# Two layers of cross-attention and dense mixture-of-experts on 8 cores: bank sets by pair, one transposition of maxima per attention, shifts by GpSimd's queue, new orders

**Trace summary.** The page is one execution under the profiler, slowest core; times in us unless marked ns, Lnnn a source line. Parts: engine busy times, 40 slices in busy tenths (PEclk is TensorE's granted clock), DMA queues, the critical chain, the costliest instruction groups (busy, mean ns, idle before and its releaser), DMA issues.

```text
span 101.7 us, 2908 instructions; the slowest of 8 cores (100.4 to 101.7 us)
## 1 busy us (share of the span) xinstructions
PE 96.7 (95%) x1104; PEld 88.7 (87%) x1104; DVE 63.0 (62%) x211; ACT 50.9 (50%) x150; POOL 10.6 (10%) x21
## 2 busy tenths in 40 slices
PE   5998999899999999999999999989999999999990
PEld 3795788689899999999998999879989999999990
DVE  5649718579858467649984777799516656513131
ACT  0533184332872645164206842854899566565640
POOL 7600200200000200020000020800000206000000
PEclk9999999999999999999999999999999999999999
DMA  1999999999999300000000000000000000000100
GB/s 39 199 242 289 316 327 327 330 305 311 345 340 329 127 3 3 6 0 0 0 6 0 0 0 10 0 0 0 0 6 0 0 6 0 0 0 3 32 0 26
DMA packets 3503, 9.99 MB, mean 98 GB/s; under 512 B 401, under 2 KB 1185, under 8 KB 3490
## 3 DMA queue, kind: packets, MB, share of 16 engines
q1 hardware_dynamic: 3328, 9.60, 30.2%
q10 hardware_dynamic: 162, 0.21, 0.8%
HBM read 9.68 MB, written 0.13 MB: 96 GB/s over the span
## 4 chain that ended last, share of the span: by engine, by line
PE 89%; DVE 4%; POOL 2%; issue 2%; DVEq 0%
PE banks L555 28%; PE banks L548 27%; PE banks L369 6%; PE banks L478 4%; PE banks L493 3%; PE banks L516 3%; PE banks L505 3%; PE banks L461 2%; POOL expd L339 2%; PE banks L485 1%; DVE max_cols L787 1%; DVE q_tile L749 1%; PE banks L378 1%; PE banks L525 1%; PE banks L415 1%
## 5 line engine op out<-in xcount | busy, mean ns | idle before, releaser
L650 ACT ACTIVATE hidden<-banks,late_sb 128x128 f32<-128x128 f32 x102 | 30.1, 368 | 25.8 <-PE banks L548 25.6
L548 PE MATMUL banks<-xt,w_sb 128*128 128x128 f32 x256 | 36.7, 280 | 0.0
L555 PE MATMUL banks<-w_sb,hidden 128*128 128x128 f32 x256 | 35.0, 277 | 0.0
L548 PEld LDWEIGHTS banks<-xt,w_sb 128*128 128x128 f32 x256 | 32.3, 191 | 1.3 <-issue 0.4
L555 PEld LDWEIGHTS banks<-w_sb,hidden 128*128 128x128 f32 x256 | 31.6, 192 | 0.4 <-issue 0.2
L335 POOL TENSOR_TENSOR rstd<-var_eps,minus_half 128x1 f32<-128x1 f32 x8 | 4.4, 550 | 71.3 <-DVE var_eps L723 71.3
L928 DVE SCALAR_TENSOR_TENSOR ctx_sb<-banks,gates_wide,ctx_sb 128x128 f32<-128x128 f32 x16 | 5.6, 349 | 9.0 <-PE banks L555 8.8
L912 DVE TENSOR_SCALAR hidden<-banks,late_sb 128x128 f32<-128x128 f32 x26 | 7.9, 345 | 2.9 <-PE banks L548 2.6
L618 ACT ACTIVATE probs<-banks 128x512 f32<-128x512 f32 x12 | 6.2, 602 | 4.3 <-PE banks L493 4.3
L369 PE MATMUL banks<-warm 128*128 128x256 bf16 x38 | 7.3, 337 | 1.1 <-DVE warm L943 1.1
L928 DVE SCALAR_TENSOR_TENSOR early_sb<-banks,gates_wide,early_sb 128x128 f32<-128x128 f32 x16 | 5.5, 347 | 4.1 <-PE banks L555 4.1
(11 more groups left out here) (113 smaller groups left out, 108.7 us busy)
## 6 DMA issues: line engine op xcount, KB each, us to landing
w_sb<-experts SPq DMA_DIRECT2D x16, 512.0 KB, 14.7
attn_w_sb<-attn_w SPq DMA_DIRECT2D x1, 384.0 KB, 6.2
late_sb<-late SPq DMA_DIRECT2D x1, 272.0 KB, 5.9
ctx_sb<-ctx_w ACTq DMA_DIRECT2D x1, 192.0 KB, 2.8
second_sb<-second SPq DMA_DIRECT2D x1, 192.0 KB, 2.9
ctx_sb<-ctx_w SPq DMA_DIRECT2D x1, 128.0 KB, 4.9
early_sb<-early SPq DMA_DIRECT2D x1, 72.0 KB, 2.6
out<-early_sb SPq DMA_DIRECT2D x1, 64.0 KB, 3.1
```

The costliest lines, as they stand in the source:

```text
L548: last = pe.matmul(bank_of(piece)[:, columns(n)], w_sb[:, layer, e, columns(2 * half + n)], xt2[:, b, :], start=True, stop=True)
L555: last = pe.matmul(y_of(layer, b, e), hidden_of(layer, b, e)[:, c, :], w_sb[:, layer, e, FF + c * P:FF + (c + 1) * P], start=c == 0, stop= ...
L650: ins = act.activation(hidden_of(layer, b, e)[:, c, :], bank_of(piece)[:, columns(n)], (ACT.Relu, ACT.Gelu)[layer], bias=late_sb[:, C_B1 + ...
```

**Timings so far.**

| what | value |
|---|---|
| median of 3 runs | 104.0 us (103.49 to 105.32) |
| profiled execution, its own time | 103.49 us |
| its span on the slowest core | 101.7 us (cores: 100.4 to 101.7) |
| TensorE busy | 96.7 us, 95% of the span, 1104 products |
| VectorE busy | 63.0 us, 62%, 211 instructions |
| ScalarE busy | 50.9 us, 50%, 150 instructions |
| GpSimd busy | 10.6 us, 10%, 21 instructions |
| DMA | 9.99 MB, nearly all in the first 34 us |
| chain that ended last | 89% TensorE, 4% VectorE, 2% GpSimd |

**Computes.**

```python
def attention(q, k, v, tau, delta):            # q is the normalised x, k = v = ctx
    qh, kh, vh = heads(q @ Wq.T + bq), heads(k @ Wk.T + bk), heads(v @ Wv.T + bv)   # 16 heads of 8
    scores = einsum('blhe,bshe->bhls', qh, kh) * tau + delta      # one shift a key token
    a = softmax(scores / sqrt(8))
    return einsum('bhls,bshd->blhd', a, vh).reshape(B, L, 128) @ Wo.T + bo

def experts(x):                                # layer 0: ReLU, layer 1: GELU (erf) and a softmax over all gates
    h = act(einsum('td,edf->etf', x, W1) + b1)                    # 8 experts, 128 -> 512
    return sum_e gate[t, e] * (h[e] @ W2[e] + b2[e])              # gate: the top two of 8

for layer in (0, 1):                           # x (16, 128, 128), ctx (16, 128, 128)
    x = x + attention(layernorm(x), ctx, ctx, tau, delta)
    x = x + experts(layernorm(x))
```

**Change tried.** Five things change. In the first attention the scores of head groups 0 and 1 go to banks 4 to 7 and those of groups 2 and 3 to banks 0 to 3, and VectorE takes the maxima of a pair of groups in one reduction. In the three later attentions VectorE reduces one bank at a time, into a tile in which the four groups of a quadrant lie in the same 32 columns, so that a single transposition turns all of them; four instructions then add the turned rows to the queries, each with a column mask that keeps its own group's row. Batch 1's first keys are computed without line products; two DMAs on GpSimd's queue write their shift rows, and batch 1's scores wait for them. The fills within the program go, except one, and those at the start are 16 + 1. The orders of all engines are new, and some evacuations move between ScalarE and VectorE.

```diff
@@ -25,8 +25,11 @@
 HEAD_OF = tuple(0 if j < HG - 1 else 1 for j in range(HG))
 SHIFT_ROWS = (HROWS - HD, 0)
 MAX_ROWS = (HROWS - HD + 1, 1)
+TURNED_ROWS = tuple(HROWS - 1 - 3 * j for j in range(HG))
+ONE_ROWS = tuple(frozenset((MAX_ROWS[place], *(TURNED_ROWS[j] for j in range(HG) if HEAD_OF[j] == place))) for place in range(2))
 MAX_W = (HG - 1) * P + MAX_ROWS[0] - MAX_ROWS[1] + P
 FIRST = (0, 0)
+FIRST_MAXIMA = 2
 EXPERTS = 8
...
@@ -41,7 +44,8 @@
 E_X, E_TAU = 0, P
 E_MASK = E_TAU + NB
 E_ONE = E_MASK + HG
-E_BQ = E_ONE + HG
+E_TURNED = E_ONE + HG
+E_BQ = E_TURNED + HG
 E_KB = E_BQ + LAYERS
 N_EARLY = E_KB + 2 * LAYERS
 
@@ -74,22 +78,21 @@
 
 
 ORDER = """
-fill:15,3,0 fill:2,6,1 key0:0 xT1:0,0 v0:0 fill:2,5,2 q:0,0,1 q:0,0,0 fill:4,7,3 fA:1 fA:0 fA:3 fA:2 v0:1 fill:3,3,4 fT:0 fT:1 fBq:0
-fB:0,0 fB:0,1 fB:1,0 fS:0,0 fS:0,1 fS:0,2 fS:0,3 xT1:0,1 fS:1,0 fS:1,1 fS:1,2 fS:1,3 fill:2,7,5 q:0,1,0 key0:1 fill:1,5,6 wo:0,0
-fill:8,5,7 A:0,1 fill:1,6,8 xT2:0,0 value:1 H:0,0,0,0 key1:0 H:0,0,0,1 H:0,0,5,0 mT:0,1,0 lg:0,0 mT:0,1,1 H:0,0,5,1 H:0,0,1,0
-B:0,1,0 H:0,0,4,0 Y:0,0,0,0 H:0,0,4,1 Y:0,0,0,1 H:0,0,2,0 D:0,1,0 D:0,1,1 D:0,1,2 D:0,1,3 O:0,1,0 O:0,1,1 O:0,1,2 O:0,1,3 H:0,0,3,0
-H:0,0,1,1 wo:0,1 Y:0,0,1,0 H:0,0,6,0 H:0,0,2,1 Y:0,0,1,1 Y:0,0,2,0 H:0,0,7,0 gT:0,0 H:0,0,3,1 xT2:0,1 Y:0,0,2,1 Y:0,0,3,0 lg:0,1
...
+fill:16,3,0 v0:0 fill:1,7,1 xT1:0,0 key0:0 q:0,0,1 q:0,0,0 v0:1 key0:1 fA:1 fA:0 fA:3 fA:2 fBq:0 fT:0 fT:1 fB:0,0 fB:0,1 fB:1,0
+fS:0,0 fS:0,1 fS:0,2 fS:0,3 fS:1,0 fS:1,1 fS:1,2 fS:1,3 xT1:0,1 q:0,1,0 wo:0,0 value:1 A:0,1 xT2:0,0 lg:0,0 H:0,0,0,0 H:0,0,0,1
+key1:0 H:0,0,5,0 mT:0,1 Y:0,0,0,0 H:0,0,5,1 H:0,0,1,0 B:0,1,0 H:0,0,4,0 H:0,0,4,1 Y:0,0,1,0 Y:0,0,0,1 H:0,0,2,0 H:0,0,1,1 D:0,1,0
+D:0,1,1 D:0,1,2 D:0,1,3 O:0,1,0 O:0,1,1 O:0,1,2 O:0,1,3 Y:0,0,1,1 H:0,0,2,1 wo:0,1 H:0,0,3,0 Y:0,0,2,0 H:0,0,3,1 gT:0,0 Y:0,0,2,1
+H:0,0,6,0 Y:0,0,3,0 Y:0,0,4,0 Y:0,0,4,1 xT2:0,1 Y:0,0,3,1 H:0,0,6,1 lg:0,1 H:0,0,7,0 gb:0,0 Y:0,0,5,0 H:0,0,7,1 H:0,1,0,0 Y:0,0,5,1
+Y:0,0,6,0 Y:0,0,6,1 Y:0,0,7,0 Y:0,0,7,1 H:0,1,1,0 H:0,1,0,1 Y:0,1,0,0 gT:0,1 H:0,1,2,0 H:0,1,2,1 Y:0,1,0,1 xT1:1,0 H:0,1,4,0
...
@@ -100,17 +103,20 @@
 
     kind, at = piece[0], piece[1:]
     if kind == "key0":
-        return (7,)
+        return (0,) if at[0] else (7,)
     if kind == "key1":
         return (7,)
     if kind == "value":
         return (6,)
     if kind == "v0":
-        return (1,) if at[0] else (0,)
+        return (3,)
     if kind == "fill":
         return ()
+    if kind in ("xT1", "q") and at[:2] == FIRST:
+        return (at[2] + 1 if kind == "q" else 0,)
     if kind == "fA":
-        return tuple(range(4)) if at[0] % 2 else tuple(range(4, 8))
+        half, second_one = divmod(at[0], 2)
+        return () if not second_one else tuple(range(4)) if half else tuple(range(4, 8))
     if kind == "fB" and at[0]:
         return tuple(range(4))
     if kind == "fB":
@@ -126,7 +132,9 @@
         return tuple(range(first, first + 4))
     if kind == "B":
         return ()
-    if kind in ("q", "mT", "H"):
+    if kind == "mT":
+        return (first,)
+    if kind in ("q", "H"):
         return (first + at[-1] + (kind == "q"),)
     if kind in ("O", "D"):
         return () if at[2] else (first + (kind == "D"),)
@@ -138,7 +146,7 @@
 def reader_of(piece, n):
 
     kind, at = piece[0], piece[1:]
-    if kind == "fA" or kind == "A":
+    if kind == "fA":
         return banks_of(piece)[0]
     if kind in ("fBq", "fB"):
         return n - n % 2
@@ -150,6 +158,8 @@
     kind, at = piece[0], piece[1:]
     if kind == "fBq":
         return True
+    if kind == "fA":
+        return at[0] % 2 == 1
     if kind == "fS":
         return at[1] != HG - 1
     if kind in ("O", "D"):
...
@@ -213,7 +224,8 @@
         var_eps, rstd, minus_half = (sb(n, [P, NB]) for n in ("var_eps", "rstd", "minus_half"))
         xn, xt, xt2 = sb("xn", [P, NB, P]), sb("xt", [P, NB, P]), sb("xt2", [P, NB, P])
         k_tile, q_tile, q_max = sb("k_tile", [P, LAYERS, 2, T]), sb("q_tile", [P, NB, HG, P]), sb("q_max", [P, NB, HG, P])
-        max_cols, max_t = sb("max_cols", [P, NB, MAX_W]), sb("max_t", [P, 2, P])
+        max_cols, max_t = sb("max_cols", [P, MAX_W]), sb("max_t", [P, 2, P])
+        max_wide = sb("max_wide", [P, NB, P])
         v_sb = sb("v_sb", [P, LAYERS, NB, HG * V_STEP])
         probs = sb("probs", [P, NB, HG, UNITS * P])
         den_w = sb("den_w", [P, HG * (VW + HD)])
@@ -235,6 +247,7 @@
         in_early, in_second, in_lines = sem("in_early"), sem("in_second"), sem("in_lines")
         in_ctx = [sem(f"in_ctx{b}") for b in range(NB)]
         in_late, in_attn_w, in_b2, in_shift = sem("in_late"), sem("in_attn_w"), sem("in_b2"), sem("in_shift")
+        in_first_shift = sem("in_first_shift")
         in_expert = [[sem(f"in_expert{layer}_{e}") for e in range(EXPERTS)] for layer in range(LAYERS)]
         out_done = sem("out_done")
         line_zeros = sem("line_zeros")
@@ -285,10 +298,10 @@
                 return second_sb[:, S_VALUE:S_VALUE + P]
             return attn_w_sb[:, columns(ATTN_W.index((layer, name)))]
 
-        def max_slice(b, j):
+        def max_slice(j):
 
             at = j * P + MAX_ROWS[0] - MAX_ROWS[HEAD_OF[j]]
-            return max_cols[:, b, at:at + P]
+            return max_cols[:, at:at + P]
 
         def hidden_of(layer, b, e):
             return hidden[:, turn_of(layer, b, e) % HIDDEN, :, :]
@@ -338,6 +351,12 @@
                 pool.wait_ge(shifted_ready[b], 2)
                 pool.tensor_tensor(expd[:, b, :], euler[:, :], shifted[:, b, :], ALU.pow).then_inc(exp_ready[b], 1)
 
+            def first_shift_rows():
+                pool.wait_ge(*read_out(("key0", 1)))
+                for place in range(2):
+                    pool.dma_start(k_tile[SHIFT_ROWS[place]:P:HROWS, 0, place, tokens(1)],
+                                   lines[0:1, L_DELTA + P:L_DELTA + 2 * P].broadcast_to([HG, P])).then_inc(in_first_shift, 16)
+
             pool.memset(ones_sb[:, :], 1.0).then_inc(pool_step, 1)
             pool.memset(euler[:, :], float(np.e)).then_inc(pool_step, 1)
             pool.memset(minus_half[:, :], -0.5)
@@ -349,9 +368,9 @@
             pool.wait_ge(pool_step, 3)
             pool.memset(den_w[:, :].rearrange("p (u z) -> p u z", u=HG)[:, :, 0:HD], 1.0).then_inc(den_w_ready, 1)
 
-            inverse_deviation(0, 0, 0); inverse_deviation(0, 0, 1); inverse_deviation(0, 1, 0); inverse_deviation(0, 1, 1)
-            inverse_deviation(1, 0, 0); inverse_deviation(1, 1, 0); inverse_deviation(1, 0, 1); router_exponential(0)
-            inverse_deviation(1, 1, 1); router_exponential(1)
+            inverse_deviation(0, 0, 0); inverse_deviation(0, 0, 1); first_shift_rows(); inverse_deviation(0, 1, 0)
+            inverse_deviation(0, 1, 1); inverse_deviation(1, 0, 0); inverse_deviation(1, 1, 0); inverse_deviation(1, 0, 1)
+            router_exponential(0); inverse_deviation(1, 1, 1); router_exponential(1)
 
 
         @block.tensor
@@ -374,11 +393,12 @@
                     if b == 0:
                         pe.wait_ge(in_lines, 16)
                     for place in range(2):
-                        at = L_PLACE + place * P
-                        pe.matmul(bank_of(piece)[:, columns(place)], attn_weight(0, f"k{place}"), ctx_t[:, tokens(b)],
-                                  start=True, stop=False)
-                        last = pe.matmul(bank_of(piece)[:, columns(place)], line_sb[:, at:at + P],
-                                         line_sb[:, L_DELTA + b * P:L_DELTA + (b + 1) * P], start=False, stop=True)
+                        last = pe.matmul(bank_of(piece)[:, columns(place)], attn_weight(0, f"k{place}"), ctx_t[:, tokens(b)],
+                                         start=True, stop=b == 1)
+                        if b == 0:
+                            at = L_PLACE + place * P
+                            last = pe.matmul(bank_of(piece)[:, columns(place)], line_sb[:, at:at + P],
+                                             line_sb[:, L_DELTA:L_DELTA + P], start=False, stop=True)
                     last.then_inc(attn_full, 1)
                 elif kind == "key1":
                     pe.wait_ge(in_attn_w, 16)
@@ -418,15 +438,15 @@
                     pe.wait_ge(*read_out(("q", 0, 0, j - 2)) if j > 1 else (first_query_step[j], 1))
                     pe.wait_ge(*read_out(("key0", 0)))
                     for u in range(HG):
-                        last = pe.matmul(bank[4 * (1 - j % 2) + u][:, columns(j // 2)], q_tile[quadrant(u), 0, j, :],
+                        last = pe.matmul(bank[4 * (1 - j // 2) + u][:, columns(j % 2)], q_tile[quadrant(u), 0, j, :],
                                          k_tile[quadrant(u), 0, HEAD_OF[j], tokens(0)], start=True, stop=True)
-                    last.then_inc(attn_full, 1)
+                    if j % 2 == 0:
+                        last.then_inc(attn_full, 1)
                 elif kind == "fT":
                     half, = piece[1:]
```

(144 more changed lines are left out.)

69 lines of the change are left out of this document (15 added, 54 removed).

**After the run.** New time over old: 1.0163, so slower.

The changed kernel takes 105.28 us (median of 4 runs, 104.99 to 105.66) against 103.81 us before (median of 4): ratio 1.0163, 95% interval 1.012 to 1.0207. It is slower by 1.6%, where 101.2 us was forecast. The profiled execution took 104.99 us, its span on the slowest core is 103.3 us.

A forecast was written before the change was run, and what follows sets the result against it. TensorE was taken to set the time from 22 us on, a chain of short steps before. 1.4 + 0.5 + 1.0 - 0.3 = 2.6 us gave 101.4 us, put at 101.2 for the new orders, range 99.2 to 103.6 us.

The forecast's parts named there:

- fills were counted as nothing: Before 22 us, warm-up products only pass waits; removing most of them from 16.04 to 21.57 us gives nothing by itself.
- a rival with a small chance: Without fills, gaps of 1 to 2 us drop TensorE to 1.2 GHz, products up to the sums double: 105 us; slower 0.08.
- First stage: From 10.57 to 16.04 us, sorting banks by pair leaves less after the last maximum: 1.4 of 5.5 us go.
- The second layer's value products and the router product run inside a wait: Batch 0's five records of 0.11 us move from the filled part into the wait before 21.57 us: 0.5 us.
- Nine transpositions less: In the filled part, three later attentions need one transposition instead of four; nine records of 0.11 us leave: 1.0 us.
- New waits: In the filled part, more maxima and additions give DVE about 2 us more, but it has idle time: 0.3 us lost.
- batch 1's line products: From 16.04 to 21.57 us latency sets the time and batch 1's products fit beneath; removing line products gives nothing by itself.

**Why the prediction was wrong.**

**The main cause: fills were counted as nothing.** Fills are products whose results nobody reads. The prediction said that taking them out of TensorE's waits in the first stage (the first attention, up to the first experts at about 21 us) gives nothing by itself, and kept the fall of TensorE's clock as a rival with a small chance. That rival is what happened. TensorE's busy time from 14 to 18 us fell from 4.00 us to between 2.79 and 3.07 us on all eight cores; then the granted clock of two of the eight cores in the profiled run stood at 0.50 (1.2 GHz) for about 6.8 us, and those two took 103.2 and 103.3 us where the other six took 100.0 to 101.1 us. With 16 unread products put back into those waits and nothing else changed, no core lost its clock in mid-run and the time fell from 105.3 to 102.9 us, 2.4 us (ratio to the kernel before 0.9937 instead of 1.0163). Taking the fills out of the kernel before brought cores with a mean clock of 0.967 in four runs of ten, each at 105.8 to 105.9 us; the other six took 103.2 to 104.3 us. Putting the line products back in place of GpSimd's DMAs did not remove the loss (106.6 us), so the new DMAs are not its cause. In one of the four runs of the changed kernel the slowest core, at 103.2 us, had no recorded loss of clock; that one stays open.

The Trainium skill, "TensorE: Matmul & The Clock Gate", Part 1, says that the gate is set by how busy the array has recently been, and that what it looks at runs freely and does not begin with the kernel. The trace agrees as far as it goes: cores with the same waits and the same 2.79 us of work came out differently, and other cores were hit in other runs.

**Where the rival's size was off.** The prediction had gaps of 1 to 2 us bring the fall about, earlier, over the attention's products, at a cost of 3.6 us against its sum (105 against 101.4 us). The gaps were four of 0.4 us, the fall came at about 18.7 us and it cost a core about 2.6 us (103.3 against a median of 100.8 us; 2.9 us counted from the first score product, 95.4 against 92.5 us).

**What a core with full clock gained: 0.65 us, where 2.6 us were forecast.** With the clock held by the fills the ratio is 0.9937. By terms:

- *First stage, 1.4 us forecast, 0.5 to 0.65 measured* (core 1: first experts from 21.10 to 20.59 us; counted from the first score product, 13.12 and 12.47 us, 0.65 us). The forecast rests in part on a misreading. It took the value product and three fills of the kernel before, 0.8 us, as standing between the last maximum and the transpositions. They ran almost wholly under the last reduction and cost nothing: the transpositions began 0.11 us after its end, and in the changed kernel 0.14 us after it. Core 1 before (start, length, engine, what; L787 maxima, L369 fills, L429 transpositions, L461 sums):

```profile
9.87 1.29 DVE L787 TENSOR_REDUCE max_cols<-banks 128x4 f32<-128x512 f32 x2
...
10.95 0.49 PE L369 MATMUL banks<-warm 128*128 128x256 bf16 x3
11.27 0.60 PE L429 MATMUL banks<-ident_sb,max_cols 128*128 128x128 f32 x4
...
13.74 0.30 PE L461 MATMUL banks<-probs,v_sb 128*32 128x128 f32 x2
```

and after (L803 maxima, L481 sums):

```profile
8.92 2.36 DVE L803 TENSOR_REDUCE max_cols<-banks 128x8 f32<-128x1024 f32 x2 [0.22 <-PE banks L441]
...
13.35 0.30 PE L481 MATMUL banks<-probs,v_sb 128*32 128x128 f32 x2
```

  The last maximum ends at 11.16 and at 11.28 us, both times 3.2 us after the first score product: two reductions of a pair take 2.36 us and the four took 2.61 us with one short instruction between them, but the first can only start once both score groups of its pair are there. What was gained lies between the last maximum and the first sums, 2.58 us before and 2.07 us after. The first pair's transposition and query products did run under the second reduction, as forecast. Its products with the turned maxima did not: TensorE's list has the second pair's transposition ahead of them, and takes it in order.
- *The second layer's value products and the router product run inside a wait, 0.5 us forecast, none measured.* A misreading too: the value products stood in that wait before the change, between the transposition at 20.35 us and the experts. From the start of that transposition to the next product behind the wait 0.75 us pass before and 0.72 us after; with the value products gone from it, 0.41 us of it is idle. The router product only moved.
- *Nine transpositions less, 1.0 us forecast, 0.8 to 1.0.* Nine products of the same length put back in their place cost 0.8 us of the time, and 1.0 us from the first score product to the end in the traces. This step held.
- *New waits, 0.3 us forecast, 1.0 measured.* From 54 to 70 us TensorE idles 1.46 us instead of 0.43 us on core 0. It waits for the second layer's first rows, the end of batch 0's attention. The scores of that attention start 0.64 us earlier than before (46.50 against 47.14 us), yet the second scores start at the same time:

```profile
46.50 1.17 PE L497 MATMUL banks<-k_tile,q_tile 32*128 32x128 f32 x32
...
51.15 1.12 DVE L829 SCALAR_TENSOR_TENSOR q_max<-banks,early_sb,q_tile 128x128 f32<-128x128 f32 x4 [0.67 <-PE banks L504]
...
52.42 0.93 PE L510 MATMUL banks<-q_max,k_tile 32*128 32x384 f32 x8
```

```profile
47.14 1.17 PE L478 MATMUL banks<-k_tile,q_tile 32*128 32x128 f32 x32
...
51.44 0.76 DVE L809 TENSOR_TENSOR q_max<-banks,q_tile 128x256 f32<-128x256 f32 x2 [0.31 <-PE banks L485]
...
52.45 0.93 PE L493 MATMUL banks<-q_max,k_tile 32*128 32x384 f32 x8
```

(core 0, after and then before: start, length, engine, what; L497 and L478 are the first scores, L829 and L809 the additions, L510 and L493 the second scores). Four reductions and four additions take VectorE 3.8 us where one and two took 3.1 us (4 x 0.68 + 1.12 against 2.29 + 0.76), and the new order puts two more expert pieces between the two scores. Which of the two holds the lead back was not separated by a run. That the wait itself is free time is shown: eight more products put into it left the time at 102.8 us.

Sum of the measured terms: 0.65 + 0 + 0.8 to 1.0 - 1.0 = 0.45 to 0.65 us, beside the 0.65 us that the kernel with fills gained (0.75 us counted from the first score product, 93.2 to 92.5). Removing batch 1's line products, counted as nothing, is part of the first 0.65: with them put back and the new DMAs left out, the first experts came 0.2 to 0.5 us later on cores with full clock. Without the fills the clock takes 2.4 us of that away, and the kernel ends 1.6% slower.

**What to carry to other kernels.**

Products that nobody reads, placed in TensorE's waits, are part of the timing: before taking them out, compare the engine's busy share with and without them, and look at the clock of every core, since the time is that of the slowest. When a change frees TensorE, put the fills back first and judge the rest of the change then. Work saved on a full engine counts where it lies on the chain that the next stage waits for; in the wait of such a chain, 0.9 us more cost nothing here. Before products are counted as gained, look whether they run under another engine's work: those behind the third of four reductions ran under the fourth.

**What was not expected of the hardware.**

TensorE's granted clock fell to 1.2 GHz although no single wait in the stretch was longer than 0.42 us and the engine was busy for 70% of it (2.79 of 4 us). The fall is not the same on all cores: two of eight in the profiled run, and other cores in the other runs. In the kernel before without fills, cores with 1.05 to 1.61 us of work from 8 to 10 us lost the clock at 11 to 14 us in one execution, while others with 1.47 and 1.60 us kept it.

A core with a recorded mean clock of 1.000 can have run its first products at half the rate. With the 16 fills put back, two products took one core 0.43 us instead of 0.22 until about 9.5 us; its first score product came at 10.00 us, on the other seven at 7.3 to 8.5 us, and its span was 102.6 us where theirs were 99.9 to 101.0 us.
